# Who loads the cards of the expert tiles: GpSimd's gathers against SyncE's loads

### What is the reference?

```python
# x: 16 batches x 256 tokens x 256, layers before left out
logits = jnp.einsum('bsh,eh->bse', x, router_w)
probs = jax.nn.softmax(logits, axis=-1)
weights, indices = jax.lax.top_k(probs, K)          # K = 2 of E = 8
weights = weights / (weights.sum(axis=-1, keepdims=True) + 1e-06)
h13 = jnp.einsum('bsh,ehi->bsei', x, w13)           # 256 -> 2 x 512
gate, up = jnp.split(h13, 2, axis=-1)
h = jax.nn.silu(gate) * up
y = jnp.einsum('bsei,eih->bseh', h, w2)             # 512 -> 256
y_sel = jnp.take_along_axis(y, indices[..., None], axis=2)
return (y_sel * weights[..., None]).sum(axis=2)     # then x + this
```

### What does the change do?

GpSimd gathers the cards of the first four tiles only. SyncE loads the cards of sure tiles 4 to 11 ahead of the announcement of the first experts' weights, and those of the other 28 sure tiles behind the loads of the last four experts' weights. The late cards are loaded in two parts, 8 and 23, and the rows of the first 8 late tiles wait for the first part only. ScalarE's own wait for the late cards is gone, and the order strings are made anew for it.

```diff
-        CHUNKS = [0, 4, 12] + list(range(14, N_SURE + 1, 2))
+        N_OWN, N_NEXT, N_LATE_1 = 4, 12, 8
...
-            def load_late_cards():
-
-                with sp.Fori(N_FIRST, NJ - N_OUT) as j:
+            def load_cards(lo, hi, q):
+
+                with sp.Fori(lo, hi) as j:
                     row = sp.value_load(plan[0:1, 1, bass.ds(j, 1)], min_val=0, max_val=E * CAP)
                     sp.dma_start(cards[:, bass.ds(j, 1)].rearrange("p o c -> p (o c)"), cards_dram[bass.ds(row, P), :]) \
-                      .then_inc(cards_in[1], 16)
+                      .then_inc(cards_in[q], 16)
 
             def other_weights():
 
+                sp.wait_ge(plan_step, PLAN_SURE)
+                sp.wait_ge(carded, 16 * N_CARDS[0])
+                load_cards(N_OWN, N_NEXT, 0)
                 for e in range(E // 2):
                     announce(e)
                 after(sp, tL, "x_out", B, 0)
                 for e in range(E // 2, E):
                     load_weights(e)
+                load_cards(N_NEXT, N_FIRST, 1)
+                load_cards(NJ - N_OUT, NJ, 1)
                 for e in range(E // 2, E):
                     announce(e)
 
             def last_cards():
 
                 sp.wait_ge(pads_ready, N_PADS)
-                sp.wait_ge(carded, 16 * sum(N_CARDS))
+                sp.wait_ge(carded, 16 * (sum(N_CARDS) + N_OWN))
...
                 sp.wait_ge(padded, 16 * (E + 1))
-                load_late_cards()
+                sp.wait_ge(cards_in[1], 16 * (N_SURE - N_NEXT))
+                load_cards(N_FIRST, N_FIRST + N_LATE_1, 1)
+                sp.wait_ge(cards_in[1], 16 * (N_SURE - N_NEXT + N_LATE_1))
+                load_cards(N_FIRST + N_LATE_1, NJ - N_OUT, 1)
...
             def gather(j, q):
 
-                if j < N_FIRST or j >= NJ - N_OUT:
-                    pool.wait_ge(cards_in[0], 16 * min(hi for hi in CHUNKS if hi > sure_at(j)))
+                if N_FIRST <= j < NJ - N_OUT:
+                    n = N_SURE - N_NEXT + (N_LATE_1 if j < N_FIRST + N_LATE_1 else N_LATE)
+                    pool.wait_ge(cards_in[1], 16 * n)
+                elif sure_at(j) < N_OWN:
+                    pool.wait_ge(carded, 16 * (N_CARDS[0] + N_OWN))
+                elif sure_at(j) < N_NEXT:
+                    pool.wait_ge(cards_in[0], 16 * (N_NEXT - N_OWN))
                 else:
-                    pool.wait_ge(cards_in[1], 16 * N_LATE)
+                    pool.wait_ge(cards_in[1], 16 * (N_SURE - N_NEXT))
...
             def tiles():
 
-                for lo in range(4, 12, 2):
-                    sure_cards(lo, lo + 2)
-                    yield
                 for j in (2, 3):
...
                     gather(j + 4, j % 2)
                     yield
-                    if 2 * j + 12 < N_SURE:
-                        sure_cards(2 * j + 12, 2 * j + 14)
-                        yield
                     scatter(j, j % 2)
...
             steps(N_DRAIN, N_FIRST)
-            act.wait_ge(cards_in[1], 16 * N_LATE)
             steps(N_FIRST, NJ - 1)
...
 DRAIN = {
-    "Pool": "dxddxxxxxxxxxxxxxxdxxxxxxxxxxxxxxxxpxxpxxpxxpxxpxxpxxpxxpxxxxxxxxxxxxxxxxxxx",
+    "Pool": "dxddxxxxxxxxdxxxxxxxxxxxpxxpxxpxxpxxpxxpxxpxxpxxxxxxxxxxxx",
```

More of the change, by code:

```diff
@@ L630, in sure_cards @@
             def sure_cards(lo, hi):
-                if lo and lo in CHUNKS:
-                    pool.wait_ge(cards_in[0], 16 * lo)
                 for k in range(lo, hi):
@@ L636, in sure_cards @@
                     pool.indirect_dma_start(cards[:, j, :], None, cards_dram[:, :],
-                                            bass.IndirectOffsetOnAxis(ap=card_row[:, k:k + 1], axis=0)).then_inc(cards_in[0], 16)
+                                            bass.IndirectOffsetOnAxis(ap=card_row[:, k:k + 1], axis=0)).then_inc(carded, 16)
             def gather(j, q):
-                if j < N_FIRST or j >= NJ - N_OUT:
-                    pool.wait_ge(cards_in[0], 16 * min(hi for hi in CHUNKS if hi > sure_at(j)))
+                if N_FIRST <= j < NJ - N_OUT:
[5 more added lines that the diff above has]
+                    pool.wait_ge(cards_in[0], 16 * (N_NEXT - N_OWN))
                 else:
-                    pool.wait_ge(cards_in[1], 16 * N_LATE)
+                    pool.wait_ge(cards_in[1], 16 * (N_SURE - N_NEXT))
                 if j >= 2:
@@ L1900 @@
     "SP": "dd",
-    "Pool": "dxddxxxxxxxxxxxxxxdxxxxxxxxxxxxxxxxpxxpxxpxxpxxpxxpxxpxxpxxxxxxxxxxxxxxxxxxx",
-    "ScalarE": "xdxddxxddxxxxddxxxdxxdxxxxdxdxxpxxxxxxxxxxxxxxxxxxxxxxxxxxxxxxxxxxxxxxxxxxxxxxxxxxxxxxxxxxxxxxxxxxxx"
+    "Pool": "dxddxxxxxxxxdxxxxxxxxxxxpxxpxxpxxpxxpxxpxxpxxpxxxxxxxxxxxx",
+    "ScalarE": "xdxddxxxddxxxxddxxxxdxxdxxxxxdxdxpxxxxxxxxxxxxxxxxxxxxxxxxxxxxxxxxxxxxxxxxxxxxxxxxxxxxxxxxxxxxxxxxxx"
                "",
-    "TensorE": "dxdxxdxdxdxdxdxxdxxdxdxxdxxdxdxxdxxxxxdxdxxxxxxxxxpxxxxxxxxxxxxxxxxxxxxxxxxxxxxxxxxxxxxxxxxxxxxxxxxx"
+    "TensorE": "dxdxxdxdxxdxdxxdxxdxdxxdxxdxdxxdxxdxxxxxdxdxxxxxxxxpxxxxxxxxxxxxxxxxxxxxxxxxxxxxxxxxxxxxxxxxxxxxxxxx"
                "xxxxxxxxxxxxxxxxxxxxxxxxxxx",
-    "VectorE": "ddddxxddddxddxddxddxddxxdddxxdppppxxpppppppppppxxpppppppppppxxppppppppppppxxppppppppppxxpppppxxxxxxx"
+    "VectorE": "ddddxxddddxxddddxxddxxddxdddxxxdpppppppppppppxxppppppppppppxxpppppppppppppxxppppppppppxxpppppxxxxxxx"
                "xxxxxxxxxxxxxxxxx",
```

### Where does the old version spend its time?

One profiled execution on the slowest core, in us unless ns is written; L12 is line 12 of the kernel. 1 busy time (PEld: TensorE's weight loads), 2 busy tenths in 40 slices (PEclk: granted clock), 3 DMA queues, 4 the chain that ended last, 5 costly groups with the idle time before them and its releaser, 6 DMA issues. The chain is left out here.

```text
span 1769.0 us, 30723 instructions
## 1 busy us (share of the span) xinstructions
PE 1575.6 (89%) x9786; PEld 1181.9 (67%) x9787; DVE 959.6 (54%) x2138; ACT 775.6 (44%) x1771; POOL 651.5 (37%) x934
## 2 busy tenths in 40 slices
PE   6687899999999999999999999685799799999994
PEld 5565787877877877878778778463566455565563
DVE  1235777767767767777777677756335122222220
ACT  3233365464564664654645646342333133333331
POOL 2102224134133232242341341358367744444441
PEclk9868999999999999999999999886899899999997
DMA  7310111111111111111111111400332342222224
GB/s 211 81 15 10 28 15 26 31 24 25 28 25 25 20 27 30 15 25 30 24 25 28 25 26 21 156 11 7 113 91 37 30 46 47 43 43 44 43 43 113
DMA packets 202125, 75.52 MB, mean 43 GB/s; under 512 B 166404, under 2 KB 196724, under 8 KB 200276
## 3 DMA queue, kind: packets, MB, share of 16 engines
q1 hardware_dynamic: 180160, 51.01, 13.0%
q0 software_dynamic: 16960, 18.73, 7.4%
q10 hardware_dynamic: 4948, 5.05, 0.8%
HBM read 47.56 MB, written 31.35 MB: 45 GB/s over the span
## 5 line engine op out<-in xcount | busy, mean ns | idle before, releaser
L1334 PE MATMUL ps<-w_experts,hT 128*128 x568 | 262.0, 603 | 3.8 <-issue 2.4
L604 POOL TENSOR_TENSOR s_C<-s_C,small_C 128x616 f32<-128x616 f32 x64 | 78.0, 1219 | 390.0 <-DVE small_C L1555 389.9
L1839 DVE SCALAR_TENSOR_TENSOR th<-th,ps 128x512 f32<-128x512 f32 x71 | 48.9, 688 | 294.9 <-ACT th L926 294.9
L1334 PEld LDWEIGHTS ps<-w_experts,hT 128*128 128x128 f32 x568 | 102.9, 192 | 112.6 <-issue 112.2
L1355 PE MATMUL ps<-w_experts,innerT 128*128 x568 | 141.0, 393 | 10.8 <-ACT innerT L956 8.5
L1138 PEld LDWEIGHTS ps<-vmain_C,pT_C 128*128 128x128 f32 x1024 | 129.1, 196 | 21.8 <-ACT pT_C L822 11.6
L1123 PE MATMUL ps<-kbd_C,qT_C 64*128 64x308 f32 x512 | 106.7, 495 | 38.9 <-ACT qT_C L801 17.8
L1138 PE MATMUL ps<-vmain_C,pT_C 128*128 128x34 f32 x1024 | 133.1, 276 | 8.6 <-ACT pT_C L822 8.5
L814 ACT ACTIVATE s_C<-s_C 128x512 f32<-128x512 f32 x128 | 81.7, 638 | 113.7 <-POOL s_C L604 65.9
L1355 PEld LDWEIGHTS ps<-w_experts,innerT 128*128 128x128 f32 x568 | 106.6, 198 | 25.8 <-issue 13.3
L582 POOL TENSOR_TENSOR s_A<-s_A,small_A 128x1408 f32<-128x1408 f32 x16 | 41.0, 2562 | 208.3 <-DVE small_A L1517 208.3
(11 more groups left out here) (274 smaller groups left out, 3529.9 us busy)
## 6 DMA issues: line engine op xcount, KB each, us to landing
w_experts<-in_w SPq DMA_DIRECT2D x8, 1024.0 KB, 9.3
vw_A<-v_scratch SPq DMA_DIRECT2D x256, 22.0 KB, 1.9
w<-in_proj SPq DMA_DIRECT2D x4, 1024.0 KB, 8.3
x_A<-in_x SPq DMA_DIRECT2D x16, 256.0 KB, 2.8
v_scratch<-v_A SPq DMA_DIRECT2D x16, 256.0 KB, 2.2
kbd_C<-keys_of_context SPq DMA_DIRECT2D x256, 9.6 KB, 1.7
sum_scratch<-x_out_C SPq DMA_DIRECT2D x16, 256.0 KB, 2.2
rows<-h_C SPq DMA_DIRECT2D x16, 256.0 KB
```

The costliest lines, as they stand in the source:

```text
L604: pool.tensor_tensor(t["s"][:, u % 2], t["s"][:, u % 2], mx.unsqueeze(2).broadcast_to([P, HH, SC]), ALU.subtract).then_inc(s["shift_p"], 1)
L1334: last = pe.matmul(gu[:, q, g], hT[:, q, k], w13(e, k, g), start=(k == 0), stop=(k == KD - 1))
```

### How fast was the old version?

| | |
|---|---|
| time, median of 3 runs | 1762.86 us (1762.47 to 1764.21) |
| the profiled execution's own time | 1770.84 us |
| its span | 1769.0 us |
| TensorE busy over the span | 1575.6 us (89%) |
| GpSimd busy over the span | 651.5 us (37%) |

### What was predicted before the run?

TensorE sets the pace at 5.82 us per expert tile unless others are late; GpSimd's lateness loses 23.0 us. Less about 7 left over, 16 us are won: 1747 us, 8 times in 10 between 1738 and 1756 us.

### Did it help?

The edit saved 1.2% of the run time.

The changed kernel takes 1742.58 us (median of 4 runs, 1739.56 to 1744.98) against 1762.66 us for the kernel before: 20.1 us less, a ratio of 0.9878 with a 95% interval of 0.9845 to 0.9912. The time lies in the predicted range. The two profiled executions differ by more, with spans of 1743.0 and 1769.0 us. About 4 us of that stand there ahead of the expert tiles: SyncE issues the same store of sums at 1252.50 us here and at 1256.63 us before.

The account below looks back on a forecast made before the run.

Parts of the forecast that it names:

- the place and the engine: Expert tiles, 1366.57 to 1436.16 us: eight tiles took 69.6 us against 46.6 at TensorE's pace, 23.0 lost, GpSimd late.
- some 45 us foreseen: SyncE's 28 sure card loads, after the second weights: in within about 45 us, before tile 12 asks at about 1345 us.
- the gathers alone: GpSimd, 1358 to 1408 us: twelve card gathers, 15.3 us, go; the sixteen card scatters left almost fit into a tile.
- what is left: Expert tiles: 5 to 8 us of the 23.0 stay, for SyncE's pads from 1406.55 us on and GpSimd's small excess.
- nothing before 1350 us: Before 1350 us: TensorE is nearly full, so no change was expected there.
- The forecast of 16 us: Whole kernel: gain of 23.0 less about 7, so 16 us, giving 1747 us.
- the rival: Tile 4 or 12: card loads behind weights hold gathers over 20 us, about 1770 us; slower by over 0.2% had 0.06.

### Why was the prediction right, and where its terms were off?

**The main cause.** Between two evictions of y 69.6 us apart, eight expert tiles cost the kernel before 23.0 us, because GpSimd issued for 8.4 to 11.0 us per tile, without a wait, against TensorE's 5.82 us: rows, sums, scatters of late cards and gathers of sure cards, all in one order. The sums then landed too late for ScalarE, which waits for the sum of two tiles earlier before it writes y, and the rows too late for TensorE. The change takes 12 card gathers, about 15 us, out of GpSimd's work of 1358 to 1408 us and spaces the late scatters one per tile. GpSimd then needs 5.86 us per tile, and the loss, counted over eleven tiles, falls from 23.4 to 1.1 us. With the 28 gathers issued once more by GpSimd, the late scatters packed as before, and everything else as changed, the kernel took 1769.94 us beside 1768.82 us for the kernel before (1.0011): the gain was gone. With additions on GpSimd of 0.98 us each in place of the gathers, and no transfer, it was gone too (1.0028). Some 4 us of that time are a slowed VectorE ahead of these tiles; over the eleven tiles 18.5 us were lost, and VectorE's two instructions per tile there took 0.69 us each as in the changed kernel. So it is GpSimd's instruction time that counts, and the transfers aren't needed for the loss.

**Right: the place and the engine.** The prediction put the loss between the eleventh and the nineteenth eviction of y (tiles 10 and 18), on GpSimd, and expected SyncE's loads to cost nothing there. SyncE loaded the 28 sure cards in 40.77 us, against some 45 us foreseen, and they were issued by 1325 us, before GpSimd gathers the rows of tile 12.

**Half said: the gathers alone.** The sum paid the gain with the removed gathers and took it for granted that the late scatters fit into the tiles. With the gathers gone but the late scatters packed as before the kernel took 1760.03 us (0.9949), about half of the gain; with the gathers there and the late scatters spaced it took 1766.59 us (0.9985, interval with 1 in it). Neither part is enough: GpSimd has to be at TensorE's pace in every tile, and only the kernel with both is, at 5.86 us.

**Off: what is left.** The prediction left 5 to 8 us for SyncE's writes of the pads and for GpSimd's excess, at about 6.2 us per tile. Before, 13.8 us were lost by tile 14, ahead of the pads, and 8.8 us at tile 15, beside them. After the change GpSimd needed 5.86 us, so there was hardly an excess, and 1.1 us were left. The pads still slowed the sums: the one scattered at 1400.46 us held GpSimd until 1408.85 us, and the one at 1409.51 us let ScalarE go only at 1418.80 us, about 8.4 and 9.3 us where 4 us is usual (1419.51 to 1423.56 us for the scatter behind them). But the first of them started 1.58 us after its eviction of y, where a scatter had started 15.5 us after its own before the change, and two tiles, 11.6 us, nearly cover the delay. By these timelines what the pads cost depends on how late GpSimd is when they come: with the late scatters packed, 6 us or more behind, tiles 15 and 16 came 8.91 and 12.37 us after the tiles ahead of them.

**Off: nothing before 1350 us.** From tile 0 to tile 7 the changed kernel takes 51.95 us, before 50.02 us: 1.9 us are lost. It is the new order, not SyncE's loads: the kernel before with the order strings of the change alone takes 51.89 us there, and the change with the other engines in their order of before 49.62 us. Together, 22.3 us won and 1.9 us lost give 20.4 us, and the medians differ by 20.1. The forecast of 16 us was too small by the left-over that did not come.

**On the rival.** The fear that SyncE's card loads, landing behind the weights, would hold up the gathers of rows of tile 4 or 12 did not come true: by the timeline of GpSimd these gathers, at 1293.37 and 1351.33 us, waited for TensorE and for a sum, not for cards. The eight early loads do delay the start a little: TensorE waited 0.49 us for SyncE before its first expert product, and the second half of the weights went out after them.

### What carries over to other kernels?

When a helper engine issues work for several purposes in one order, add up its time per step, gaps included, and hold it against the pace of the engine that should set it: here 5.86 against 5.82 us is nearly free, and 8.4 to 11.0 us over five tiles, with the pads behind them, cost 23.0 us in eight. Moving work to an idle engine paid here even at a higher price for each piece (1.46 us on SyncE, 1.27 on GpSimd), but look in the same go at how what remains is spaced, since either alone gave half or nothing. And a disturbance that one cannot remove, as the pads, was cheap here where the engine that met it was on time.

### What did the runs show of the hardware?

- While nine writes of 1 KB each (the pads), in pieces of 8 bytes, from SyncE were on their way, GpSimd's scatters of sums landed late in all eight kernels: after about 8.4 and 9.3 us in the changed one and up to 11.7 us (1432.08 to 1443.74 us, gathers put back and late scatters spaced), where 4 is usual. This is so in the kernel with additions in place of the gathers too (1404.72 to 1415.40 us). No run leaves the pads out, so that they are the reason is argued from the times alone. The Trainium skill, DMA: Bandwidth & Descriptors, section Specifications, says that transfers under 512 B are done by read-modify-write; whether that is what holds up the sums no run here shows.
- A gather of 1 KB costs GpSimd 0.97 us of its own time and a gap of 0.30 us. The Trainium skill, GPSIMD Engine Reference, section When to use GPSIMD, says that cores of this engine write the descriptors of its DMAs themselves; whether that is what fills the 0.97 us no run here shows.
- GpSimd's additions slowed VectorE. In the kernel with additions in place of the gathers a VectorE instruction of the routing, 128x64 with two inputs, took 1.66 us beside them and 0.22 us in the changed kernel, and TensorE waited 2.69 us for the routing behind it; that lies in tile 6, which took 4.1 us longer than with the gathers. The timeline of VectorE, first of the kernel with the additions and then of the changed one:

```profile
1332.25 1.66 DVE L1744 TENSOR_TENSOR rk<-logits,best 128x64 f32<-128x64 f32 x1
1333.94 1.02 DVE L1745 TENSOR_TENSOR rk<-rk,tab 128x64 f32<-128x64 f32 x1
```

```profile
1332.48 0.22 DVE L1732 TENSOR_TENSOR rk<-logits,best 128x64 f32<-128x64 f32 x1
1332.73 0.30 DVE L1733 TENSOR_TENSOR rk<-rk,tab 128x64 f32<-128x64 f32 x1
```

The Trainium skill, GPSIMD Engine Reference, section Key points, says that GpSimd shares its SBUF interfaces with VectorE, with contention where a VectorE instruction has two SBUF inputs. The trace agrees, with 1.66 against 0.22 us.
